# Two halves of the batch: one after the other, or in alternation with shared and private PSUM banks

## The edit

Both halves become a `Stream` with tiles of its own for `h`, `xn`, `xT` and a private PSUM bank (6 or 7). Each layer is cut into a head (norm, transposes), a main part and, where there is one, a tail; the second feed-forward layer with softmax becomes two layers, `ffn2a` (attention, then gates as its tail) and `ffn2b` (experts). Main parts use the six shared banks 0 to 5 and wait (`enter`) until the main part before, of the other stream, has left; heads and tails use the stream's own bank. Each engine's program becomes a generator for each stream, and a table of counts says how many steps of one stream, then of the other, are put into the engine's queue. There is one block for all layers; the barriers between layers go, and SyncE clears the semaphores that are used again. The lacing of the first group's Mamba tail into the scan goes: projection, norms and MLP of both groups follow the scan, through the one private bank. The folding of weights that stood between the first Mamba layer and `ffn0` goes into the main part of the first stream's `ffn0`.

```diff
+class Stream:
+    def __init__(self, nc, w, s):
+        self.s, self.side = s, w.psum[6 + s]
...
+        self.h = w.hs[s]
+        self.xT, self.xn = sb("xT", [128, GROUPS, COLS]), sb("xn", [TP, NT, D])
...
+class Layer:
...
+    def enter(self, eng):
+        if self.nth:
+            for left in self.w.left.values():
+                eng.wait_ge(left, self.nth)
+    def leave(self, eng, engine, last, value):
+        eng.wait_ge(last, value)
+        eng.sem_inc(self.w.left[engine], 1)
...
+def head_tensor(pe, w, st, xn_ready, turned, xT_ready):
+    for g in range(GROUPS):
+        pe.wait_ge(xn_ready, g + 1)
+        if g:
+            pe.wait_ge(xT_ready, g)
+        turn_tokens(pe, w, st.side, tiles(st.xn, g)).then_inc(turned, 1)
+        yield
...
+def ffn0(nc, w, st):
...
+    def tensor(pe):
+        layer.begin(pe)
+        yield from head_tensor(pe, w, st, xn_ready, turned, xT_ready)
+        layer.enter(pe)
...
+        layer.leave(pe, "tensor", y_ps, NT)
+        layer.end(pe, "tensor")
+        yield
...
+def take_turns(turns, lanes):
+    for i, count in enumerate(turns):
+        for _ in range(count):
+            next(lanes[i % PASSES])
+    for rest in lanes:
+        for _ in rest:
+            pass
+TURNS = {
+    "tensor": (
+        6, 2, 103, 4, 2, 67, 1, 33, 1, 1, 1, 1, 3, 6, 1, 1, 3, 2, 15, 6, 1, 10, 1, 1, 14, 1, 3, 1, 12, 14, 1, 3,
...
+LAYERS = [mamba, ffn0, attn1, ffn1, attn2, ffn2a, ffn2b, attn3, ffn3]
...
-        for p in range(PASSES):
-            w.p, w.h = p, w.hs[p]
-            with ExitStack() as early:
-                if p == 0:
-                    clear(begin(nc, early, d, w))
-                clear(mamba(nc, d, w))
-                if p == 0:
-                    clear(fold(nc, w))
-            for layer in LAYERS:
-                new = layer(nc, d, w)
-                w.used_sems[0].close()
-                w.used_sems = new
+        @block.tensor
+        def _(pe):
+            take_turns(TURNS["tensor"], [lane(st, "tensor", pe) for st in w.streams])
...
```

More of the change, by code:

```diff
@@ new lines, with __init__, sem, begin @@
+class Layer:
+    def __init__(self, nc, w, st, name):
+        self.w, self.st, self.k = w, st, len(st.layers)
+        if self.k >= 2:
+            st.free += st.layers[self.k - 2].sems
+        self.name, self.sems = name, []
+        self.nc = nc
+        self.main, self.side = w.memory.main(name), w.memory.side(name, st.s)
+        self.nth = 2 * self.k + st.s
+        st.layers.append(self)
+    def sem(self, *names):
+        new = []
+        for n in names:
+            new.append(self.st.free.pop(0) if self.st.free else self.nc.alloc_semaphore(f"s{self.st.s}_{self.name}_{n}"))
+        self.sems.extend(new)
+        return new if len(new) > 1 else new[0]
+    def begin(self, eng):
+        if self.k >= 2:
+            eng.wait_ge(self.st.cleared, self.k - 1)
+            eng.sem_inc(self.w.begun, 1)
+    def enter(self, eng):
[5 more added lines that the diff above has]
+        eng.sem_inc(self.w.left[engine], 1)
+    def end(self, eng, engine, last=None, value=0):
+        if last is not None:
+            eng.wait_ge(last, value)
+        eng.sem_inc(self.st.done[engine], 1)
@@ L338, in begin @@
     return sems
[L341 to L393, removed]
@@ new lines, in fold_tensor @@
+def fold_tensor(pe, w, vo_done):
+    pairs = w.pairs
+    pe.wait_ge(w.late, 16 * 4)
+    for i, (vT, wo) in enumerate(((pairs["a1_WvT"], pairs["a1_Wo"]), (pairs["a3_WvT"], pairs["a3_Wo"]))):
+        rows = vT.shape[2]
+        for hd in range(8):
+            at = slice(64 * (hd % 2), 64 * (hd % 2) + 64)
+            last = pe.matmul(w.psum[2 * i + hd % 2][0:rows, hd // 2 * D:(hd // 2 + 1) * D], vT[at, hd // 2, :],
+                             wo[at, hd // 2, :], start=True, stop=True)
+        last.then_inc(vo_done, 1)
+        yield
@@ new lines, in fold_scalar @@
+def fold_scalar(act, w, vo_done, vo_copied):
+    act.wait_ge(w.late, 16 * 4)
+    act.activation(w.f2_w13[:, :], w.f2_w13[:, :], ACT.Copy, scale=w.f2_ln2[:, 0:1])
+    act.activation(w.f1_qT[0:D, :, :], w.f1_qT[0:D, :, :], ACT.Copy, scale=4.0)
+    for i, (t, rows) in enumerate(((w.a1_Wvo, D), (w.a3_Wvo, D + 1))):
+        act.wait_ge(vo_done, i + 1)
+        for odd in range(2):
+            act.activation(t[0:rows, odd:8:2, :], w.psum[2 * i + odd][0:rows, 0:4 * D].rearrange(
+                "p (h n) -> p h n", h=4), ACT.Copy).then_inc(vo_copied, 1)
+            yield
@@ L401, in normalize @@
 def normalize(dve, steps, groups, eps, var_ready, rstd_ready, base, centre=True, ready=None, again=0.0):
-    squared_rows(dve, steps, [t[0:4] for t in groups], centre)
+    yield from squared_rows(dve, steps, [t[0:4] for t in groups], centre)
     f, back = groups[0][0].shape[2], len(groups) - 1
@@ new lines, in ffn0 @@
+    layer = Layer(nc, w, st, "ffn0")
+    sb, sem = layer.main, layer.sem
+    xn, xT = st.xn, st.xT
+    hid = sb("hid", [128, GROUPS, 2, COLS])
+    best, code_max, total = sb("best", [TP, NT]), sb("code_max", [TP, NT]), sb("total", [TP, NT])
+    z, code, hot, ex = (sb(n, [TP, NT, 8]) for n in ("z", "code", "hot", "ex"))
+    prod = sb("prod", [TP, 2, 8, D])
+    v_step = Steps(sem("v_step"))
+    var_ready, rstd_ready, xn_ready, turned, xT_ready = sem("var", "rstd", "xn_ready", "turned", "xT_ready")
@@ new lines, in scalar @@
+    def scalar(act):
+        layer.begin(act)
+        yield from head_scalar(act, st, turned, xT_ready)
+        layer.enter(act)
+        if st.s == 0:
+            yield from fold_scalar(act, w, vo_done, vo_copied)
+        for g in range(GROUPS):
+            for c in range(2):
+                act.wait_ge(h_ps, 2 * g + c + 1)
+                w.tables.use(act, "gelu_and_others")
+                act.activation(hid[:, g, c, :], ps[2 * g + c][:, 0:COLS], ACT.Gelu).then_inc(hid_ready, 1)
+                yield
+        for g in range(GROUPS):
+            act.wait_ge(z_ready, g + 1)
+            w.tables.use(act, "exp_and_others", "natural_log_exp_and_others")
+            act.activation(tiles(ex, g), tiles(z, g), ACT.Exp).then_inc(ex_ready, 1)
+            yield
+        layer.leave(act, "scalar", ex_ready, GROUPS)
+        layer.end(act, "scalar")
+        yield
@@ new lines, in attn1, with gpsimd @@
+    s_ps, probs_ready, o_ps, o_read, summed = sem("s_ps", "probs_ready", "o_ps", "o_read", "summed")
+    ps = w.psum
+    def gpsimd(pool):
+        layer.begin(pool)
+        yield from head_gpsimd(pool, w, st, var_ready, rstd_ready)
+        if st.s == 0:
+            pool.wait_ge(rstd_ready, GROUPS)
+            layer.enter(pool)
+            pool.memset(vals[:, :, :, D:D + 1], 1.0).then_inc(ones_ready, 1)
+            layer.end(pool, "gpsimd", ones_ready, 1)
+        else:
+            layer.end(pool, "gpsimd", rstd_ready, GROUPS)
+        yield
@@ new lines, in scalar @@
+    def scalar(act):
+        layer.begin(act)
+        yield from head_scalar(act, st, turned, xT_ready)
+        layer.enter(act)
+        for g in range(GROUPS):
+            for c in range(4):
+                act.wait_ge(kq_ps, 4 * g + c + 1)
+                if g:
+                    act.wait_ge(feat_ready, 4 * (g - 1) + c + 1)
+                act.activation(below[:, c, :], ps[c][:, 0:COLS], ACT.Relu, scale=-1.0).then_inc(below_ready, 1)
+                yield
+            for c in range(4):
+                act.wait_ge(below_ready, 4 * g + c + 1)
+                w.tables.use(act, "exp_and_others", "natural_log_exp_and_others")
+                act.activation(below[:, c, :], below[:, c, :], ACT.Exp, scale=-1.0).then_inc(below_exp, 1)
+                yield
+            for u in range(U):
+                i = g * U + u
+                act.wait_ge(v_ps, i + 1)
+                act.activation(vals[:, i, :, 0:D], ps[4 + i % 2][0:TP, :].rearrange("p (h n) -> p h n", h=8),
+                               ACT.Copy).then_inc(v_ready, 1)
+                yield
+        layer.leave(act, "scalar", v_ready, NT)
+        layer.end(act, "scalar")
+        yield
@@ L1561, in pe_turn_maxima, with diagonal @@
[L1561 to L1569 removed]
+    def diagonal(self, bank):
+        return self.w.psum[bank][0:TP, 0:2 * self.W3].rearrange("p (k c n) -> p k c n", k=2, c=3)[:, :, 0:3:2, :]
@@ new lines, in pe_masked_scores, with pe_maxima @@
+    def pe_masked_scores(self, pe, i):
+        bank = self.s_bank(i)
+        self.pe_scores(pe, i, bank, True)
+        ident = self.w.ident_b[:, :].unsqueeze(1).unsqueeze(1).broadcast_to([128, 2, 2, TP])
+        for j in range(2):
+            last = pe.matmul(self.diagonal(bank + j), self.w.maskQ[:, :], ident, start=False, stop=True)
+        last.then_inc(self.s_ps, 1)
+    def pe_maxima(self, pe):
+        mask = self.w.maskQ[:, :].unsqueeze(1).unsqueeze(1).broadcast_to([128, 2, 2, TP])
+        for i in range(2 * self.halves):
+            h, bank = i // 2, self.max_bank(i)
+            if i >= 3:
+                pe.wait_ge(self.max_ready, i - 2)
```

(226 more changed lines are left out.)

4015 lines of the change are left out of this document (2106 added, 1909 removed), and 13 rows, old and new, of the table TURNS.

## The program it belongs to

```python
h = _L0_tok_ref(x, L0_tok_W, L0_tok_b)
h = jnp.concatenate([h, txt], axis=1)
h = h + _L0_attn_ref(_layernorm(h, axis=-1), ...)   # Mamba block: conv, scan over 164 steps, 16 states, then a GELU MLP
h = h + _L0_ffn_ref(_layernorm(h, axis=-1), ...)    # 8 experts, best one
h = h + _L1_attn_ref(_layernorm(h, axis=-1), ...)   # causal linear attention
h = h + _L1_ffn_ref(_layernorm(h, axis=-1), ...)    # softmax attention by experts, gates, a small MLP, two norms
h = h + _L2_attn_ref(_layernorm(h, axis=-1), ...)   # attention without softmax
h = h + _L2_ffn_ref(_layernorm(h, axis=-1), ...)    # softmax attention, then 8 gated experts, best two
h = h + _L3_attn_ref(_layernorm(h, axis=-1), ...)   # softmax attention with a filter and a sin/exp/cos factor
h = h + _L3_ffn_ref(_layernorm(h, axis=-1), ...)    # 8 experts, best two
return h
```

## Where the time went without the edit

| what | value |
|---|---|
| median of 3 runs | 1338.7 us (1337.39 to 1339.54) |
| span of the profiled execution | 1337.8 us |
| PE busy | 898.2 us (67%) |
| DVE busy | 844.8 us (63%) |
| ACT busy | 501.1 us (37%) |
| POOL busy | 161.6 us (12%) |
| mean granted TensorE clock | 0.746 of full speed |
| first half, second half of the batch | 19.9 to 679 us, 679 us to the end |

### Profiler output for the unedited kernel

The page is one execution under the profiler, slowest core; times in us unless marked ns, Lnnn a source line. Parts: engine busy times, 40 slices in busy tenths (PEclk is TensorE's granted clock), DMA queues, the critical chain, the costliest instruction groups (busy, mean ns, idle before and its releaser), DMA issues. The chain is left out here.

```text
span 1337.8 us, 18539 instructions
## 1 busy us (share of the span) xinstructions
PE 898.2 (67%) x6840; PEld 593.9 (44%) x6840; DVE 844.8 (63%) x1864; ACT 501.1 (37%) x1064; POOL 161.6 (12%) x194
## 2 busy tenths in 40 slices
PE   3775886784677767364857767867748676864657
PEld 1234355563265344353633442745535442543545
DVE  6774536626644769978378635646365456798865
ACT  1642130152323248755335312121414131786442
POOL 0441001010420000000006300010213100000000
PEclk7795886986786787555778758968959778875558
DMA  6000000000000000000000000000000000000000
GB/s 212 1 1 0 1 1 0 2 2 1 0 1 1 1 1 0 1 0 1 1 6 0 1 1 0 1 1 1 2 1 0 1 0 1 0 1 1 1 0 6
DMA packets 3004, 8.59 MB, mean 6 GB/s; under 512 B 1593, under 2 KB 1593, under 8 KB 2721
## 3 DMA queue, kind: packets, MB, share of 16 engines
q1 hardware_dynamic: 2914, 7.41, 1.8%
HBM read 7.08 MB, written 0.34 MB: 6 GB/s over the span
## 5 line engine op out<-in xcount | busy, mean ns | idle before, releaser
L464 PE MATMUL banks<-p_embed,xn 82*64 82x82 f32 x112 | 21.1, 344 | 116.1 <-DVE xn L411 116.1
L2423 PE MATMUL banks<-attn_diag,attn_e 82*82 82x82 f32 x512 | 68.9, 316 | 39.4 <-DVE attn_z L2665 20.8
L2423 PEld LDWEIGHTS banks<-attn_diag,attn_e 82*82 82x82 f32 x512 | 63.7, 226 | 51.8 <-issue 29.5
L2437 PE MATMUL banks<-attn_frac,attn_vals 82*64 82x82 f32 x512 | 42.5, 349 | 59.0 <-DVE attn_frac L2700 59.0
L1655 ACT ACTIVATE ffn_probs<-banks 82x984 f32<-82x984 f32 x40 | 37.3, 982 | 103.9 <-PE banks L1544 103.9
L444 POOL TENSOR_TENSOR ffn_sums<-ffn_sums,neg_half 82x4 f32<-82x4 f32 x20 | 19.8, 1004 | 412.4 <-DVE ffn_sums L407 412.4
L464 PEld LDWEIGHTS banks<-p_embed,xn 82*64 82x64 f32 x112 | 12.8, 159 | 123.0 <-DVE xn L411 123.0
L544 POOL TENSOR_TENSOR mamba_drive<-mamba_spread_b,mamba_dtx 128x328 f32<-128x328 f32 x64 | 57.0, 898 | 70.0 <-DVE mamba_dtx L768 36.2
L2437 PEld LDWEIGHTS banks<-attn_frac,attn_vals 82*64 82x64 f32 x512 | 35.9, 224 | 66.5 <-DVE attn_frac L2700 33.3
L832 DVE TENSOR_TENSOR_SCAN mamba_state<-banks,mamba_drive 128x328 f32<-128x328 f32 x64 | 53.3, 832 | 14.5 <-issue 7.8
L1587 DVE TENSOR_REDUCE ffn_maxima<-banks 82x4 f32<-82x328 f32 x80 | 47.9, 660 | 15.5 <-PE banks L1555 15.5
(11 more groups left out here) (438 smaller groups left out, 2424.5 us busy)
## 6 DMA issues: line engine op xcount, KB each, us to landing
p_rest<-p_rest_dram SPq DMA_DIRECT2D x1, 2476.0 KB
low<-p_low_rest_dram SPq DMA_DIRECT2D x1, 1524.5 KB
patches<-p_patches_dram SPq DMA_DIRECT2D x3, 288.0 KB, 3.5
p_pairs<-p_pairs_dram SPq DMA_DIRECT2D x1, 514.0 KB
p_scan<-p_scan_dram SPq DMA_DIRECT2D x1, 419.5 KB
p_narrow_rest<-p_narrow_rest_dram SPq DMA_DIRECT2D x1, 381.0 KB
h<-p_text_dram SPq DMA_DIRECT2D x2, 164.0 KB
out_dram<-h SPq DMA_DIRECT2D x4, 82.0 KB
```

What stands on the lines that cost most here:

```text
L464: last = pe.transpose(w.psum[bank][0:f, u * TP:(u + 1) * TP], src[:, u, :], w.ident[0:TP, 0:TP])
L2423: last = pe.matmul(ps[4 + par][0:TP, (2 * c + t) * TP:(2 * c + t + 1) * TP], e[:, i, par, c, t * TP:(t + 1) * TP], diag[:, j % 2, 2 * par ...
L2437: last = pe.matmul(ps[6 + tile % 2][par * D:(par + 1) * D, 0:TP], vals[:, 2 * (tile // 2) + t, hd * D:(hd + 1) * D], frac[:, j % STEPS, pa ...
```

## Forecast, written ahead of the run

The prediction took the kernel as one long dependent chain with engines mostly waiting. With heads and tails hidden, 1,057 us remain; adding 120 us for contention, long tails and queue order gave about 1,177, predicted as 1,175 us (1,115 to 1,245).

## On the chip

Run time went up by 7.3%.

The changed kernel takes 1438.35 us (median of 4 runs, 1426.86 to 1445.28) against 1339.12 us: the ratio is 1.0731, with a 95% interval of 1.0679 to 1.0783. It is slower by about 99 us. The profiled execution has a span of 1443.5 us.

What follows compares the result with a forecast made beforehand.

Steps and rivals of the forecast that it cites:

- the base of the sum: Whole kernel: two times 515 us for the nine main parts, about 20 us loading, one exposed 7 us head: about 1,057 us.
- The heads would be hidden: Heads and tails, 144 us in the second half, would run beside the other half's main parts; hidden entirely, about 1,057 us remain.
- Contention between main parts and tails: Tails need engines the main parts use, as in the feed-forward part and last attention: 50 us given back over both halves.
- Tails longer than the main part beside them: The Mamba tail does not fit beside the 30 us feed-forward part; a 35 us tail meets an equal one: 40 us.
- the third term: Fixed queue order lets one half's late step hold up the other, and some main parts have fewer banks: 30 us.
- The strongest way to a slower kernel: Halves wait for each other nearly every step, nothing hidden, main parts a twentieth longer: about 1,390 us; slower had chance 0.06.

## Afterwards

### Why the prediction was wrong

The kernel was forecast at 1,175 us and took 1,438 us. The main cause: the main parts did not stay as they were when they were moved into six shared PSUM banks. In the last attention the scores lost one of their two pairs of banks, so each step's scores, magnitudes, filter and next scores ran one after the other, and this phase grew from 74 us to between 127 and 130 us in each half. With the single pair alone, and the order of issue that goes with it, put into the kernel before, that kernel took 109 us longer (1449.93 us against 1340.91 us); with the second pair put back in the changed kernel, it took 86 us less (1352.02 us). The second cause: the softmax scores went from four groups of 32 TensorE rows at a time to two, which doubled the time of the products, and the granted clock of the phase fell with it from 0.89 to 0.50; alone in the kernel before, this cost 81 us, and undone in the changed kernel it gave back 60 us.

**The step that failed** is the base of the sum: the nine main parts were taken over at 515 us for each half, with a term of 30 us for fewer banks and for the fixed order of the queues together. Three phases of the main parts alone grew by 210 us over both halves. The term was an allowance without a reading behind it. The code of the change showed what to read: one pair of score banks instead of two, a wait for the step before instead of for the one before that, and a loop over two row groups instead of four. None of the three was priced.

**The heads would be hidden: right.** TensorE's wait of its transposes for the scaled rows fell from 116.1 to 26.1 us. Outside the three stretched phases the kernel saved about 110 us, and with the second pair of score banks, the four row groups and the filler products put back it took 1290.43 us, 50 us less than before the change. Direction and mechanism of the alternation were right, though no run separates the overlap from the removal of the barriers between layers. Its size was not borne out: it was to save about 160 us after everything that it gives back.

**Contention between main parts and tails, 50 us: not settled.** The forecast charged the feed-forward main part for work of the other half beside it. Its windows were 34 and 35 us instead of 30, but TensorE's products in it took 30.7 and 29.9 us from first to last, hardly longer than the 30.0 and 29.7 us before, while VectorE worked on the other half. In the longer softmax layer the exponentials of the weights took 57 us with little beside them and 64 us with the other half's tail beside them. No run measured the sum.

**Tails longer than the main part beside them, 40 us: too low, and not by length alone.** After the two Mamba main parts, 45 us passed in which almost no main part ran and TensorE worked on both Mamba tails at a granted clock of 0.50. This stretch alone exceeds the estimate for all of them. Part of it may belong to the third term, the fixed order of the queues: the first half's tail had begun beside the other half's Mamba main part, but the ScalarE step that reads its first MLP product stood behind steps of the other half, and ran 39 us after that product was issued. No run moved it forward, so the shares stay open.

**The strongest way to a slower kernel** was named as each half waiting for the other at nearly every step, so that nothing is hidden, with main parts longer by a twentieth. It had the wrong mechanism: the alternation hid work, and it was the main parts that stretched, by at least a fifth (210 of 1,030 us). The chance of 0.06 for a slower kernel was far too small, since it was attached to the wrong event.

**The linear attention** was not in the forecast by itself. Its second phase, the weighted sums, went from 23 or 24 us to 39 us in each half. Leaving out the filler products (results unread, there to keep TensorE busy) cost only 10 us in the kernel before, and putting them back in the changed kernel left the phase at 40.0 us. What holds it there stays open; the two output banks instead of four were not tried.

### What to carry to other kernels

Before the gain of an overlap is counted, price what each stage must give up to make room for it. A pair of buffers that becomes a single one turns a pipeline into a round trip, and the durations once around the loop, here 5 us through three engines, are a lower bound of its price. Here that bound would not have been enough: a step took 4.6 us before and about 8 us after. What the engines' queues hold between two rounds has to be added, such as the transposes here that stood ahead of the next scores. And when work is regrouped for banks, check that products which ran side by side on different rows of TensorE still do; a TensorE that is busy all the time may be doing half as much.

### What the runs showed of the hardware

With two row groups of 32 at work instead of four, TensorE was busy for 60.48 of 61 us and still stood at the lower clock level, 0.50 granted; with four, busy for 29.26 of 31 us, it was granted 0.89. A busy share near one did not come with the higher clock here. Eight matmul instructions on four row groups took as long as four on two, 0.55 us from start to start at the lower level.
